# Two recurrent layers over 512 steps: high and low sums in planes of a PSUM bank, input products dealt anew, another prologue

### What is the reference?

```python
# layer 0, at each step
a = x_t @ Wx + b + prev_h @ Wh
i, f, o = sigmoid(a[:, :H]), sigmoid(a[:, H:2*H]), sigmoid(a[:, 2*H:3*H])
g = tanh(a[:, 3*H:])
next_c = f * prev_c + i * g
next_h = o * tanh(next_c)
# x = x + all next_h; then layer 1, at each step
fused = sigmoid(concat([x_t, h]) @ w_W + w_b)
hidden_state, output_state = split(fused, 2)
memory_state = x_t @ wx_W + wx_b + hidden_state * (h @ wh_W + wh_b)
h_new = output_state * h + (1.0 - output_state) * tanh(memory_state)
# x = x + all h_new
```

### What does the change do?

In three of the four kinds of bank, the sums of high and low parts stand in two planes of 256 columns each (`q` is the outermost index) where they were neighbours. The biases of these banks go to 256 columns in a row, which makes one product for `b_i_hid` where there were two. In `b_mem` the pairs keep their places, since the scan reads them, but the products write them in the order high parts first, then low parts (`t m q b two`). States and inputs in float16 are stored with the part ahead of the batch. The input products and biases are dealt anew over the 8 steps of a block. In the prologue, the matrix of marks is made by VectorE from a small unit matrix, the first input's transfer is issued first, ScalarE issues three small transfers and loads a table early, the weights of layer 0 are split in halves, and those of layer 1 in eight pieces within the first eight loop bodies.

```diff
-        full = sb("full", [2 * LOW, NG * CH * S], F16)
+        full = sb("full", [2 * LOW, NB], F16)
+        unit = sb("unit", [2 * LOW, NB], F16)
...
-        x_parts = sb("x_parts", [P, XRING, HC, K, B, PART], F16)
-        x1_parts = sb("x1_parts", [P, 2, HC, K, B, PART], F16)
+        x_parts = sb("x_parts", [P, XRING, HC, K, PART, B], F16)
+        x1_parts = sb("x1_parts", [P, 2, HC, K, PART, B], F16)
...
-        h0_parts = sb("h0_parts", [P, K, B, PART], F16)
-        h1_parts = sb("h1_parts", [P, K, B, PART], F16)
+        h0_parts = sb("h0_parts", [P, K, PART, B], F16)
+        h1_parts = sb("h1_parts", [P, K, PART, B], F16)
...
-        def section(banks, first):
-            return [t[:, first:first + SECTION].rearrange("p (t m b q) -> p t m b q", t=CH, m=K, q=PART) for t in banks]
+        def section(banks, n):
+            return [t[:, :].rearrange("p (q n t m b) -> p t m q b n", q=PART, n=2, t=CH, m=K)[:, :, :, :, :, n] for t in banks]
 
         s_i = [t[:, 0:SPAN].rearrange("p (t m b) -> p t m b", t=CH, m=K) for t in b_ih]
-        s_hid = section(b_ih, SPAN)
-        s_g, s_out = section(b_gu, 0), section(b_gu, SECTION)
-        s_f, s_o = section(b_fo, 0), section(b_fo, SECTION)
-        terms = [t[:, :].rearrange("p (t m b two q) -> p t m b two q", t=CH, m=K, two=2, q=PART) for t in b_mem]
-        s_cand, s_mem = [t[:, :, :, :, 0] for t in terms], [t[:, :, :, :, 1] for t in terms]
+        s_hid = [t[:, SPAN:3 * SPAN].rearrange("p (q t m b) -> p t m q b", q=PART, t=CH, m=K) for t in b_ih]
+        s_g, s_out = section(b_gu, 0), section(b_gu, 1)
+        s_f, s_o = section(b_fo, 0), section(b_fo, 1)
+        terms = [t[:, :].rearrange("p (t m b two q) -> p t m q b two", t=CH, m=K, two=2, q=PART) for t in b_mem]
+        s_cand, s_mem = [t[:, :, :, :, :, 0] for t in terms], [t[:, :, :, :, :, 1] for t in terms]
...
+        PIECE = M1 * P // 2
+        PIECES = [(n, k, first) for n in ("wx1", "wh1") for k in range(K) for first in (0, PIECE)]
...
+            sp.dma_start(xs[:, 0:FIRST * S], x[:, 0:FIRST * S]).then_inc(dma_x0, 16)
             sp.dma_start(staged("wx0"), wx0).then_inc(dma_w["wx0"], 16)
-            sp.dma_start(xs[:, 0:FIRST * S], x[:, 0:FIRST * S]).then_inc(dma_x0, 16)
-            sp.dma_start(cond[:, :], state0).then_inc(dma_small, 16)
-            for at in (0, LOW):
-                sp.dma_start(bias[at:at + NB, :], biases).then_inc(dma_small, 16)
             sp.dma_start(staged("wh0"), wh0).then_inc(dma_w["wh0"], 16)
...
-            pool.memset(bias_rows[:, :], 0.0).then_inc(rows_zero, 1)
+            pool.memset(full[:, :], VS).then_inc(full_set, 1)
+            pool.wait_ge(full_set, 1)
+            for at in (0, LOW):
+                pool.affine_select(out=unit[at:at + LOW, :], in_=full[at:at + LOW, :], compare_op=ALU.is_equal, fill=0.0,
+                                   base=0, pattern=[[-1, NB]], channel_multiplier=1).then_inc(unit_ready, 1)
+            pool.wait_ge(unit_ready, 2)
             pool.memset(i_pairs[:, :], 0.0)
             pool.memset(keep_pairs[:, :], 0.0)
             for n, factor in enumerate((0.0, 1.0, 0.0, 1.0)):
                 ins = pool.memset(fourth(hid_fours, n), factor)
             ins.then_inc(factors_zero, 1)
-            pool.memset(full[:, :], VS).then_inc(full_set, 1)
-            pool.wait_ge(full_set, 1)
-
-            pool.memset(chosen[2 * LOW:P, :], 0.0).then_inc(chosen_ready, 1)
-            PAIRED = GROUPS.index("cand")
-            for at in (0, LOW):
-                for first, count, pattern in (
-                        (0, PAIRED, [[-K, PAIRED], [0, CH], [-1, K], [0, B]]),
-                        (PAIRED, 2, [[0, CH], [-1, K], [0, B], [-K, 2]])):
-                    names = " ".join("abcd")
-                    sizes = dict(zip("abc", (n for _, n in pattern)))
-                    here = slice(first * SPAN, (first + count) * SPAN)
-                    pool.affine_select(out=chosen[at:at + LOW, here].rearrange(f"r ({names}) -> r {names}", **sizes),
-                                       in_=full[at:at + LOW, here].rearrange(f"r ({names}) -> r {names}", **sizes),
-                                       compare_op=ALU.is_equal, fill=0.0, base=-K * first, pattern=pattern,
-                                       channel_multiplier=1).then_inc(chosen_ready, 1)
 
             def part(t, par, q):
-                return t[:, par, :, :, :, q].rearrange("p t k b -> p (t k b)")
+                return t[:, par, :, :, q].rearrange("p t k b -> p (t k) b")
+
+            def batches(scaled):
+                return scaled[:, :].rearrange("p (n b) -> p n b", b=B)
 
             def high(c, scaled, parts, par, up, done, split):
                 if c > 0:
                     pool.wait_ge(split, c)
                 pool.tensor_scalar_mul(scaled[:, :], chunk(c), VS).then_inc(up, 1)
                 pool.wait_ge(up, c + 1)
-                pool.tensor_copy(part(parts, par, 0), scaled[:, :]).then_inc(done, 1)
+                pool.tensor_copy(part(parts, par, 0), batches(scaled)).then_inc(done, 1)
...
+            act.dma_start(cond[:, :], state0).then_inc(dma_small, 16)
+            for at in (0, LOW):
+                act.dma_start(bias[at:at + NB, :], biases).then_inc(dma_small, 16)
+            act.preload_act_table(ACT.Sigmoid)
+
+            def high(n, k, first, count):
+                here = slice(first, first + count)
+                act.activation(wparts[n][:, 0, k, here], staged(n)[:, k, here], ACT.Copy, scale=WS).then_inc(hi_ready[n], 1)
+
+            for n in ("wx0", "wh0"):
                 act.wait_ge(dma_w[n], 16)
-                act.activation(wparts[n][:, 0], staged(n), ACT.Copy, scale=WS).then_inc(hi_ready, 1)
+                for k in range(K):
+                    high(n, k, 0, WCOLS[n])
             act.wait_ge(factors_zero, 1)
 
             def slot(t):
                 u = t - LAG
                 c, tt = t // CH, t % CH
+                if 1 <= t <= len(PIECES):
+                    n, k, first = PIECES[t - 1]
+                    act.wait_ge(dma_w[n], 16)
+                    high(n, k, first, PIECE)
...
-            def low(i):
-                n = ORDER[i]
-                dve.wait_ge(hi_ready, i + 1)
-                for k in range(K):
-                    ins = V.scalar_tensor_tensor(out=wparts[n][:, 1, k], in0=staged(n)[:, k], scalar=WS,
-                                                 in1=wparts[n][:, 0, k], op0=ALU.mult, op1=ALU.subtract)
-                ins.then_inc(lo_ready, 1)
+            def low(n, k, first, count, waits):
+                here = slice(first, first + count)
+                dve.wait_ge(hi_ready[n], waits)
+                V.scalar_tensor_tensor(out=wparts[n][:, 1, k, here], in0=staged(n)[:, k, here], scalar=WS,
+                                       in1=wparts[n][:, 0, k, here], op0=ALU.mult, op1=ALU.subtract).then_inc(lo_ready[n], 1)
 
             def add_parts(z, sums, done):
-                V.tensor_reduce(z[:, :], sums.rearrange("p m b q -> p (m b) q"), AX.X, ALU.add).then_inc(done, 1)
+                V.tensor_reduce(halves(z[:, :]), sums.rearrange("p m q b -> p m b q"), AX.X, ALU.add).then_inc(done, 1)
 
             def h_part(t, q):
-                return t[:, :, :, q]
-
-            low(0)
+                return t[:, :, q]
+
+            V.memset(bias_rows[:, :], 0.0).then_inc(rows_zero, 1)
+
+            V.memset(chosen[2 * LOW:P, :], 0.0).then_inc(chosen_ready, 1)
+            V.memset(cell[:, :], 0.0).then_inc(cell_ready, 1)
+            dve.wait_ge(unit_ready, 2)
+
+            def marks(n):
+                return unit[:, K * n:K * (n + 1)].unsqueeze(1).unsqueeze(3).to_broadcast([2 * LOW, CH, K, B])
+
+            PAIRED = GROUPS.index("cand")
+            for n in range(PAIRED):
+                V.tensor_copy(chosen[0:2 * LOW, n * SPAN:(n + 1) * SPAN].rearrange("r (t k b) -> r t k b", t=CH, k=K),
+                              marks(n)).then_inc(chosen_ready, 1)
+            both = chosen[0:2 * LOW, PAIRED * SPAN:].rearrange("r (t k b two) -> r t k b two", t=CH, k=K, two=2)
+            for n in range(2):
+                for t in range(CH):
+                    ins = V.tensor_copy(both[:, t, :, :, n], unit[:, K * (PAIRED + n):K * (PAIRED + n + 1)].unsqueeze(2)
+                                        .to_broadcast([2 * LOW, K, B]))
+                ins.then_inc(chosen_ready, 1)
             dve.wait_ge(dma_small, 48)
...
-            for i in range(1, len(ORDER)):
-                low(i)
+            for n in ("wx0", "wh0"):
+                for k in range(K):
+                    low(n, k, 0, WCOLS[n], k + 1)
...
+                if 1 <= t <= len(PIECES):
+                    n, k, first = PIECES[t - 1]
+                    low(n, k, first, PIECE, (t - 1) % (2 * K) + 1)
...
-            def highs(t, first, count):
-                return t[:, first:first + count * SECTION].rearrange("p (n q) -> p n q", q=PART)[:, :, 0]
-
             def biases_i_hid(par):
```

(115 more changed lines are left out.)

### What did one profiled run look like?

One profiled execution on the slowest core, in us unless ns is written; L12 is line 12 of the kernel. 1 busy time (PEld: TensorE's weight loads), 2 busy tenths in 40 slices (PEclk: granted clock), 3 DMA queues, 4 the chain that ended last, 5 costly groups with the idle time before them and its releaser, 6 DMA issues.

```text
span 1209.9 us, 91497 instructions
## 1 busy us (share of the span) xinstructions
PE 1172.9 (97%) x38725; PEld 1129.3 (93%) x38725; DVE 1004.9 (83%) x7695; ACT 771.3 (64%) x4102; POOL 334.4 (28%) x1041
## 2 busy tenths in 40 slices
PE   4999999999999999999999999999999999999995
PEld 3999999999999999999999999999999999999994
DVE  5788888888888888888888888888888888888886
ACT  4566666666666666666666666666666666666663
POOL 6222222222222222232232222222222222222211
PEclk8999999999999999999999999999999999999996
DMA  6000000000000000000000000000000000000000
GB/s 262 5 9 9 5 9 9 9 9 5 9 9 9 9 9 5 9 9 9 10 10 5 9 9 9 9 9 5 9 9 9 9 9 5 9 9 9 10 9 7
DMA packets 6089, 17.93 MB, mean 15 GB/s; under 512 B 784, under 2 KB 4912, under 8 KB 5296
## 3 DMA queue, kind: packets, MB, share of 16 engines
q1 hardware_dynamic: 5680, 12.09, 2.6%
HBM read 7.89 MB, written 4.19 MB: 10 GB/s over the span
## 4 chain that ended last, share of the span: by engine, by line
PE 96%; DVE 1%; issue 1%; POOL 1%; ACT 1%; DMA 0%; POOLq 0%; SPq 0%; DVEq 0%; ACTq 0%
PE b_i_hid L422 32%; PE b_f_o L422 28%; PE b_g_out L422 23%; PE b_mem L422 12%; DMA xs<-x 0%; POOL chosen L206 0%; DVE mem L407 0%; DVE h_all L343 0%; ACT mix_pairs L298 0%; ACT hid_fours L293 0%; DVE z_hid L316 0%; DVE h_parts L349 0%; DVE h_parts L353 0%; POOL x_parts L219 0%; POOL x_parts L222 0%
## 5 line engine op out<-in xcount | busy, mean ns | idle before, releaser
L422 PE MATMUL b_i_hid<-h_parts,wh_parts 128*128 128x16 f16 (+2 forms) x12288 | 545.8, 172 | 16.7 <-DVE h_parts L353 9.2
L422 PEld LDWEIGHTS b_i_hid<-h_parts,wh_parts 128*128 128x128 f16 x12288 | 421.1, 96 | 41.5 <-DVE h_parts L353 23.6
L422 PE MATMUL b_f_o<-h_parts,wh_parts 128*128 128x32 f16 (+1 forms) x8192 | 375.3, 177 | 1.1 <-issue 0.6
L422 PE MATMUL b_g_out<-h_parts,wh_parts 128*128 128x32 f16 (+1 forms) x8192 | 360.8, 175 | 0.7
L422 PEld LDWEIGHTS b_g_out<-h_parts,wh_parts 128*128 128x128 f16 x8192 | 278.2, 96 | 1.9 <-issue 1.1
L422 PEld LDWEIGHTS b_f_o<-h_parts,wh_parts 128*128 128x128 f16 x8192 | 273.6, 96 | 6.8 <-issue 1.3
L316 DVE TENSOR_REDUCE z_hid<-b_i_hid 128x16 f32<-128x32 f32 x512 | 98.2, 192 | 123.9 <-PE b_i_hid L422 123.9
L293 ACT ACTIVATE hid_fours<-z_hid 128x16 f32<-128x16 f32 x512 | 118.7, 232 | 118.5 <-DVE z_hid L316 118.4
L281 ACT ACTIVATE f_gate<-z_f 128x16 f32<-128x16 f32 x512 | 110.8, 216 | 128.7 <-DVE z_f L316 128.7
L422 PE MATMUL b_mem<-h_parts,wh_parts 128*128 128x32 f16 (+1 forms) x4096 | 180.1, 175 | 0.2 <-issue 0.2
L288 ACT ACTIVATE o_gate<-z_o 128x16 f32<-128x16 f32 x512 | 110.4, 216 | 103.6 <-DVE z_o L316 100.8
(11 more groups left out here) (55 smaller groups left out, 2109.7 us busy)
## 6 DMA issues: line engine op xcount, KB each, us to landing
out<-xs SPq DMA_DIRECT2D x32, 128.0 KB, 1.9
xs<-x SPq DMA_DIRECT2D x1, 3840.0 KB, 17.2
stage<-wx SPq DMA_DIRECT2D x1, 1024.0 KB, 4.9
stage<-wh SPq DMA_DIRECT2D x1, 1024.0 KB, 5.7
stage<-wx SPq DMA_DIRECT2D x1, 768.0 KB, 7.1
stage<-wh SPq DMA_DIRECT2D x1, 768.0 KB, 8.5
xs<-x SPq DMA_DIRECT2D x1, 256.0 KB, 5.1
bias<-biases SPq DMA_DIRECT2D x2, 8.0 KB, 4.3
```

The source lines that it names most:

```text
L422: return nc.tensor.matmul(o, w, rhs, start=start, stop=True, skip_group_check=True)
```

### How long did it take before?

| what | value |
|---|---|
| measured time, median of 3 runs | 1209.64 us (1204.99 to 1211.93) |
| the profiled execution's own time | 1211.57 us |
| its span in the trace | 1209.9 us |
| PE (matmuls) busy | 1172.9 us, 97% of the span, 38725 instructions |
| PEld (weight loads) busy | 1129.3 us, 93%, 38725 instructions |
| DVE / ACT / POOL busy | 1004.9 / 771.3 / 334.4 us |
| chain that ended last | PE 96%, DVE 1%, issue 1%, POOL 1%, ACT 1% |
| granted TensorE clock, mean | 0.983 |

### What did the forecast say?

The prediction took TensorE's queue of small products as the bound. Savings of 19 + 10 + 5 + 5 less 34 us gave 5 us, or 39 us were b_mem's skipping free; weighing both gave 1199 us, range 1178 to 1213 us.

### Faster or slower?

The edit hardly moved the run time (+0.4%).

The changed kernel takes 1215.64 us (median, 1212.38 to 1217.07) beside 1210.88 us for the kernel before in the same comparison: a ratio of 1.004 with a 95% interval of 1.0027 to 1.0054. It is slower by about 5 us; forecast were 1199 us and a gain.

What follows compares the result with a forecast made beforehand.

Steps and rivals of the forecast that it cites:

- savings of 39 us: Whole kernel: 19 us from biases, 10 from even dealing, 5 from contiguous input-gate reads, 5 from the prologue.
- a price of 34 us: Products into b_mem, where every write skips afterwards: 28 us for those of 64 columns, about 6 us for 32 columns.
- the case that the price is nothing: Products into b_mem: skipping writes there are free, so that the change saves 39 us.
- The prologue comes 5 to 6 us earlier: Prologue: marks on POOL (3.96 us) go, first products and a table load come earlier; weight pieces return about 1 us.
- Biases written in a row save 0.30 us per block: Bias products: 640 columns made contiguous save 275 ns, one product fewer 25 ns; 19 us in all.
- Skipping writes cost the 64-column products of b_mem 27 ns each: Input products into b_mem: 16 per block at the biases' price per column, 0.43 us per block, 28 us in all.
- What is saved or added in TensorE's queue shows in the time: 64 blocks of 8 steps: TensorE's queue of small products bounds the kernel, so changes to that queue are counted as time.
- Dealing evenly is worth 10 us: Products into b_f_o: eight take 0.30 us after light steps, 0.24 us after full; filling three light steps saves 0.15 us per block.
- Reading the input gate's operand in a row may give 5 us: Input-gate products: contiguous float16 reads of the moving operand may save 5 us, given as an estimate.
- The way to a slower end, about 1217 us: Strongest way to end slower: b_mem's skipping writes cost in full and planes lengthen reductions, another 0.2 us lost per block.

### Why was the prediction wrong?

The main cause of the slowdown is the order of writing into `b_mem`. The bank that keeps its pairs of sums side by side, because a scan reads them so, is written high parts first, then low parts, so that successive columns lie four apart. Put alone on the kernel before, this order added 11.5 us (ratio 1.0095, 1.0063 to 1.0127). Taken out of the changed kernel, by storing and writing layer 1's operands as before, it gave back about 8 us: the kernel then took 1209.12 us, and its ratio to the kernel before went from 1.004 to 0.9972 (0.9951 to 0.9993). All the rest of the change gains some 3 to 5 us. The 11.5 us for the order less 6.5 us that the prologue brings the second step forward make 5.0 us, and 4.8 us were measured; that nothing is left over is partly chance, since the smaller effects were not measured one by one.

The forecast added up savings of 39 us and a price of 34 us, and then took 1199 us, between that sum and the case that the price is nothing. Point by point:

- *The prologue comes 5 to 6 us earlier, less 1 us for the weight pieces in the first steps.* Right: the second step starts 6.5 us earlier, and at the sixteenth 5.7 us of that are left.
- *Biases written in a row save 0.30 us per block.* The mechanism was right, the size two thirds of the forecast: a product of 256 columns fell from 376 and 421 ns to 269 ns, and the queue lost 0.21 us per block. The forecast took durations, which overlap: into `b_g_out` the duration fell by 107 ns, the time from start to start only from 171 to 109 ns. The Trainium skill, "PSUM — Partial Sum Buffer", section "Specifications (TRN2)", gives PSUM lines of 8 bytes and says that access patterns that are not contiguous slow matmuls significantly. The trace agrees for single skipped columns, and narrows it: pairs of neighbours that lie 16 bytes apart were written at 29 to 30 ns per 64 columns, no slower than in other banks.
- *Skipping writes cost the 64-column products of b_mem 27 ns each, 28 us in all, and the 32-column ones 6 us.* As a price in TensorE's queue this was about right: from start to start 29.8 ns became 50.8 ns, 0.34 us per block, and the recurrent products cost 2.7 ns more each, 0.15 us per block, together 31 us in 64 blocks. (For the 6 us no working was given.) The prediction then set against this the case that the order is free, and took a middle, although the trace of the kernel before held the 55 ns between a product of 128 columns written in a row and one that skips. That moved the forecast by some 6 us, from 1205 to 1199 us; even without it the forecast would have been a gain.
- *What is saved or added in TensorE's queue shows in the time.* This step failed, and it is the larger part of the error: some 10 of the 17 us between 1199 and 1215.64 us. It was drawn from a chain that is 96% PE and an engine busy for 97%. The kernel before, with 1.7 us of input products per block taken away, got only 9 us faster (1205.49 us, ratio 0.9923), where the queue's count says 108 us; a lower granted clock (0.951 instead of 0.983) took back some 10 us more, an estimate from the blocks in which it fell. The commonest block went from 18.02 to 18.00 us, with every step at 2.24 to 2.27 us in both. So beneath the queue stands a second limit of 18.0 us per block, 2.25 us per step: the dependence from state to state. By the program it runs through TensorE, ScalarE and VectorE; the traces show that VectorE, which works in a fixed order, is busy for 15.4 us of the 18.0 us in both kernels. The kernel before lay on this limit, so the forecast savings of 19 us at the biases, 10 us by the deal and 5 us by reading in a row could not arrive: with `b_mem`'s order taken out, the commonest block of the changed kernel took 18.03 us and the mean one 18.27 us, as before the change. A price does arrive in the steps where the queue is level with the limit. With the order put alone on the kernel before, the two steps that hold eight of the costlier 64-column products went from 2.25 to 2.44 and 2.45 us and the other six stayed; in the changed kernel four of the eight steps take 2.29 to 2.44 us and the commonest block 18.31 us.
- *Dealing evenly is worth 10 us.* It was worth nothing that shows: the changed kernel with the old deal measured 1216.27 us, ratio 1.0029 (1.0008 to 1.005), which holds the 1.004 of the change itself. The likely reading, not tested by itself, is that the 0.30 against 0.24 us of eight products after a light and after a full step was waiting of TensorE for a state that comes no sooner.
- *Reading the input gate's operand in a row may give 5 us.* No row stood behind this figure. These products took 29.8 ns from start to start before and 28.9 ns after; with 16 of them per block that is 0.01 us.
- *The way to a slower end, about 1217 us: skipping writes cost in full, and planes make the reductions longer.* That 1217 us lies so near to 1215.64 us is luck. Planes don't make the reductions longer: the one into `z_f` took 192 ns on the mean before and 191 ns in planes. The skipping writes did cost in the queue what was said, but the 34 us did not arrive in full (11.5 us alone, 8 us taken back), and neither did the savings that this way still counted on.

What stays open: which link of the dependence is the one to shorten was not tried. Many blocks are longer than the commonest, in the kernel before by 14.8 us in 61 blocks, of which the two blocks with a stretch at 1.2 GHz are 2.1 us; what lengthens the others is not known. It matters for the balance: in the changed kernel these lengths add up to 7.6 us only, so the time rose by less than the commonest block did (0.29 us, or 19 us in 64 blocks).

### What carries over to other kernels?

Before counting savings on the engine that is busy for 97%, ask whether the recurrence would take as long without them: leaving out some of its independent work is a cheap test, and here 1.7 us fewer products per block moved the mean block by 0.1 us and the commonest by 0.02 us. Look at the granted clock in the same run: here it fell from 0.983 to 0.951 and hid part of the gain. Here a saving on an engine that is level with a dependence gave next to nothing, while a price on it showed in the steps where it left the level; so the two sides of a sum need not cancel one to one. When a layout is changed for one reader, look at the order in which every writer and reader walks it: a transposed view moves the skip from the write to the read rather than removing it.

### What did the runs show of the hardware that was not expected?

- A moving operand in float16 that is read by turns from two places 16 bytes apart cost no less than the skipping write: 64 columns took 61 ns of the queue where they take 29 ns in a row, and 51 ns with the skipping write. Steps of 4 bytes cost next to nothing (29.8 ns against 28.9 ns in a row). The Trainium skill, "Advanced Engine Details and Errata", section "Memory Cachelines", says that SBUF has lines of 16 bytes and that accesses which each fall into another line pay a penalty; these runs agree.
- PE's busy time hid waits almost wholly: with some 44 of 600 products fewer per block it was still busy for 17.91 of 18.00 us, while the idle time before the weight loads of the state's products into `b_i_hid` rose from 21.6 to 73.8 us in 1000 us.
- The kernel with fewer products was granted less clock: in 23 of 61 blocks it fell to the 1.2 GHz level for a stretch, in the kernel before in two. With fewer products such a block took 18.15 to 18.53 us, and every other one 18.00 us.
